# Turned maxima and first-layer ones as one-pass products; both row banks of a last-layer pair read in a row

## What was changed

The tile of the maxima becomes FP32R, and they are turned by a matrix product with an FP32R copy of the identity instead of `transpose`. In layer 0 the product that brings in the maxima takes an FP32R matrix of ones and FP32R rows, instead of an FP32 matrix of 1/128 and rows that were multiplied by 128. ScalarE makes the copy of the identity and GpSimd the ones at the start. In the last layer VectorE reads the second bank of a pair right behind the first, ahead of what else stands between them in its order.

```diff
--- before.py
+++ after.py
@@ -517,7 +517,8 @@
         scratch = sb("scratch", [P, 2, 2 * SQ])
         squared, rstd = scratch[:, 0, 0:SQ], scratch[:, 0, SQ:2 * SQ]
         row_max = sb("row_max", [P, 2, 8])
-        maxima = sb("maxima", [P, 4, P])
+        maxima = sb("maxima", [P, 4, P], F32R)
+        ones2, ident_r = sb("ones2", [P, P], F32R), sb("ident_r", [P, P], F32R)
         biased = sb("biased", [P, 2, SQ], BF16)
         probs = sb("probs", [P, RING, 2, 2, SQ])
         sums = sb("sums", [P, 2 * SQ])
@@ -528,7 +529,7 @@
         c_sq = c_rstd = kf
         nothing = biased[:, :, :].rearrange("p t q -> p (t q)")
         k_stack = ctx_n[:, :].rearrange("p (g n) -> p g n", g=SG)
-        shift0 = k_high[0:2, 0:NQ].bitcast(F32)
+        shift0 = k_high[0:2, 0:NQ]
         k_dram = {k: nc.dram_tensor(f"k_dram_{k}", [B, 4 * 2, HD * SG, SK], F32, kind="Internal").ap() for k in "x2"}
 
         def shift_rows(hp):
@@ -582,6 +583,7 @@
         zeros_made = sem("zeros_made")
         k_moved = [sem(f"keys_moved_{b}") for b in range(B)]
         q_lo_s = sem("low_parts_of_queries")
+        ones_made, ident_made = sem("ones_made"), sem("identity_made")
         chunks_added = sem("chunks_added")
         done = {"PE": sem("steps_by_tensor"), "ACT": sem("steps_by_scalar"), "DVE": sem("steps_by_vector"),
                 "Pool": sem("steps_by_gpsimd"), "SP": sem("steps_by_sync")}
@@ -721,12 +723,16 @@
             def turned_maxima(item):
 
                 g = item.args[0]
+                if g.n == 0:
+                    pe.wait_ge(ident_made, 1)
+                    pe.wait_ge(ones_made, 1)
                 pe.wait_ge(split_done, 2 * g.n + 2)
                 to = ps_t[:, 2 * (item.m % T_SLOTS), :]
                 heads = 1 if g.slot.layer == "0" else 2
                 for qt in range(2):
                     for j in range(heads):
-                        mm = pe.transpose(to[:, j * SQ + qt * P:j * SQ + (qt + 1) * P], maxima[:, 2 * qt + j, :], w("ident"))
+                        mm = pe.matmul(to[:, j * SQ + qt * P:j * SQ + (qt + 1) * P], maxima[:, 2 * qt + j, :], ident_r[:, :],
+                                       start=True, stop=True)
                 mm.then_inc(turn_full, 1)
 
             def turned_scores(item):
@@ -742,7 +748,7 @@
                 for c in range(2):
                     if s.layer == "0":
                         shift = shift0[:, of(s.b)].unsqueeze(1).to_broadcast([2, 2, SQ])
-                        pe.matmul(banks[c], w("mean")[0:2, :], shift, start=True, stop=False, tile_position=(0, 0))
+                        pe.matmul(banks[c], ones2[0:2, :], shift, start=True, stop=False, tile_position=(0, 0))
                         for i in range(2):
                             key = s.b * s.keys + (2 * c + i) * P
                             mm = pe.matmul(banks[c][:, i * SQ:(i + 1) * SQ], keys0[:, key:key + P], q0[:, of(s.b)],
@@ -986,9 +992,9 @@
                     src = row_max[:, g.n % 2, :].rearrange("p (t h) -> p t h", h=2)
                     whole = maxima[:, :, :].rearrange("p t (h r) -> p t h r", h=2)
                     high, low = whole[:, :, :, 0], whole[:, :, :, 1]
-                dve.tensor_copy(high.bitcast(F32R), src).then_inc(split_done, 1)
+                dve.tensor_copy(high, src).then_inc(split_done, 1)
                 dve.wait_ge(split_done, 2 * g.n + 1)
-                dve.tensor_tensor(low.bitcast(F32R), src, high, ALU.subtract).then_inc(split_done, 1)
+                dve.tensor_tensor(low, src, high.bitcast(F32), ALU.subtract).then_inc(split_done, 1)
 
             def step(s):
                 name, args, b = s.name, s.args, s.b
@@ -1090,9 +1096,11 @@
             for t in range(FIRST_TICK, LAST_TICK + 1):
                 for s in steps_at("DVE", t):
                     step(s)
-                if t in ROW_AT:
+                if t in ROW_AT and not (ROW_AT[t].group.slot.layer == "3" and ROW_AT[t].j == 1):
                     r = ROW_AT[t]
                     row(r)
+                    if r.group.slot.layer == "3":
+                        row(ROW_AT[t + 1])
                     if r.group.slot.layer in "0sx2" and r.qt == 1 and (r.group.slot.layer == "0" or r.hp == r.j == 1):
                         split(r.group, r)
                 if t in TURN_AT and TURN_AT[t].kind == "probs3":
@@ -1126,7 +1134,7 @@
                     g = item.args[0]
                     b = g.slot.b
                     if g.slot.layer == "0":
-                        ins = act.activation(shift0[:, of(b)], flat[0:2, 0:SQ], ACT.Identity, scale=float(P))
+                        ins = act.activation(shift0[:, of(b)], flat[0:2, 0:SQ], ACT.Identity)
                     else:
                         for hp in range(2):
                             to = q_tiles[shift_rows(hp), b, hp, g.g, :, :].rearrange("p j q -> p (j q)")
@@ -1221,6 +1229,7 @@
 
             act.preload_act_table_set("natural_log_exp_and_others")
             act.wait_ge(loaded, 16 * N_FIRST)
+            act.copy(ident_r[:, :], w("ident")).then_inc(ident_made, 1)
             for t in range(FIRST_TICK, LAST_TICK + 1):
                 for s in steps_at("ACT", t):
                     step(s)
@@ -1247,7 +1256,8 @@
                 ins.then_inc(done["Pool"], 1)
 
             pool.memset(nothing[:, :], 0.0).then_inc(zeros_made, 1)
-            pool.memset(maxima[:, :, :], 0.0)
+            pool.memset(ones2[:, :].bitcast(F32), 1.0).then_inc(ones_made, 1)
+            pool.memset(maxima[:, :, :].bitcast(F32), 0.0)
             pool.memset(v_s[:, :], 0.0)
             pool.memset(v_x[:, :], 0.0)
             pool.memset(k_tiles[:, 0, :, :, :].bitcast(F32), 0.0)
```

## The program it belongs to

```python
def layer0(q, ctx):                      # one head of 128
    s = (q @ Wq.T + bq) @ (ctx @ Wk.T + bk).T
    return softmax(s) @ (ctx @ Wv.T + bv) + q
def layer1(x, ctx):                      # 16 heads of 8
    x = norm(x + self_attention(x, bias=-slope * abs(i - j)) @ Wo.T + bo)
    x = norm(x + cross_attention(x, ctx) @ Wox.T + box)
    a, b = split(x @ w12.T + b12)
    return norm(x + (silu(a) * b) @ w3.T + b3)
def layer2(x, ctx):                      # 16 heads of 8
    x = x + cross_attention(norm(x), norm(ctx)) @ Wo.T + bo
    return x + silu(x @ W1.T + b1) @ W2.T + b2
def layer3(x, ctx, mask):                # 16 heads of 64
    s = where(mask, -inf, (x @ Wq + bq) @ (ctx @ Wk + bk).T / sqrt(128))
    return norm(softmax(s) @ (ctx @ Wv + bv) @ Wfc + bfc + x)
```

## The kernel as it stood

| what | us |
|---|---|
| time, median of 3 runs | 471.23 (470.8 to 471.64) |
| the profiled execution, its own time | 471.7 |
| its span in the profile | 469.7 |
| TensorE matmul busy (PE) | 408.8, 87% |
| TensorE weight load busy (PEld) | 236.3, 50% |
| VectorE busy (DVE) | 272.7, 58% |
| ScalarE busy (ACT) | 256.1, 55% |
| share of the chain of waits | PE 69%, DVE 14%, ACT 8% |

### Profiler output for the unedited kernel

The page is one execution under the profiler, slowest core; times in us unless marked ns, Lnnn a source line. Parts: engine busy times, 40 slices in busy tenths (PEclk is TensorE's granted clock), DMA queues, the critical chain, the costliest instruction groups (busy, mean ns, idle before and its releaser), DMA issues.

```text
span 469.7 us, 6638 instructions
## 1 busy us (share of the span) xinstructions
PE 408.8 (87%) x2309; PEld 236.3 (50%) x2310; DVE 272.7 (58%) x670; ACT 256.1 (55%) x444; POOL 37.5 (8%) x28
## 2 busy tenths in 40 slices
PE   6898889878889998798989898887879999999984
PEld 2466555654454555344555445544435555555452
DVE  5435555557768677425755657664336667467641
ACT  2215355655656667564657567457446365566641
POOL 9932003200000000000000000000000000000000
PEclk9989889999999999999999999999989999999998
DMA  8603410161321050015000100000000000000000
GB/s 308 282 1 91 125 52 2 37 147 46 61 33 45 17 78 1 0 47 92 1 0 1 45 1 1 2 0 1 0 1 0 2 1 1 0 12 2 1 1 11
DMA packets 8896, 18.23 MB, mean 39 GB/s; under 512 B 1552, under 2 KB 6672, under 8 KB 8208
## 3 DMA queue, kind: packets, MB, share of 16 engines
q1 hardware_dynamic: 8864, 17.81, 14.6%
HBM read 11.12 MB, written 2.36 MB: 29 GB/s over the span
## 4 chain that ended last, share of the span: by engine, by line
PE 69%; DVE 14%; ACT 8%; issue 6%; DMA 2%; SPq 1%; DVEq 0%; ACTq 0%
PE ps_o L833 8%; PE ps_r L718 6%; PE ps_r L715 6%; PE ps_t L888 6%; PE ps_o L905 5%; PE ps_t L752 5%; DVE row_max L944 4%; PE ps_t L806 3%; PE ps_t L801 3%; PE ps_g L866 3%; PE ps_t L729 2%; PE ps_g L849 2%; PE ps_t L774 2%; PE ps_t L786 2%; PE ps_g L874 2%
## 5 line engine op out<-in xcount | busy, mean ns | idle before, releaser
L944 DVE TENSOR_REDUCE row_max<-ps_r 128x1 f32<-128x512 f32 x132 | 88.1, 686 | 28.8 <-PE ps_r L718 23.4
L718 PE MATMUL ps_r<-k_tiles,q_tiles 128*128 128x512 f32 (+1 forms) x192 | 85.3, 459 | 18.5 <-DVE row_max L944 8.1
L1119 ACT ACTIVATE probs<-ps_t 128x1024 f32<-128x1024 f32 x66 | 67.2, 1018 | 39.8 <-PE ps_t L752 30.9
L1219 ACT ACTIVATE probs<-biased,neg_max 128x512 f32<-128x512 f32 x64 | 46.2, 722 | 42.5 <-DVE neg_max L958 42.3
L718 PEld LDWEIGHTS ps_r<-k_tiles,q_tiles 128*128 128x128 f32 x192 | 35.9, 188 | 53.0 <-DVE row_max L944 25.8
L752 PE MATMUL ps_t<-q_tiles,k_tiles 128*128 128x512 f32 x160 | 54.6, 422 | 0.2 <-ACT probs L1119 0.2
L958 DVE CUSTOM_DVE_ANT_0 biased<-ps_r,neg_mask 128x512 f32<-128x512 f32 x64 | 42.2, 686 | 19.1 <-PE ps_r L715 18.3
L888 PEld LDWEIGHTS ps_t<-w_sb,probs 128*128 128x128 f32 x256 | 28.0, 140 | 22.3 <-issue 12.1
L888 PE MATMUL ps_t<-w_sb,probs 128*128 128x128 f32 x256 | 34.2, 277 | 3.8 <-ACT probs L1219 3.3
L948 DVE CUSTOM_DVE_ANT_0 biased<-ps_r,dist_b 128x256 bf16<-128x256 f32 x64 | 25.6, 422 | 19.2 <-PE ps_r L718 16.9
L752 PEld LDWEIGHTS ps_t<-q_tiles,k_tiles 128*128 128x128 f32 x160 | 29.7, 189 | 10.9 <-issue 2.9
(11 more groups left out here) (153 smaller groups left out, 600.3 us busy)
## 6 DMA issues: line engine op xcount, KB each, us to landing
w_sb<-rest_w SPq DMA_DIRECT2D x1, 4224.0 KB, 16.8
k_tiles<-k_dram_x SPq DMA_DIRECT2D x16, 128.0 KB, 5.3
q_tiles<-hidden SPq DMA_DIRECT2D x32, 64.0 KB, 2.0
k_tiles<-k_dram SPq DMA_DIRECT2D x16, 128.0 KB, 4.8
q_tiles<-hidden SPq DMA_DIRECT2D x8, 128.0 KB, 3.3
k_tiles<-ctx_n SPq DMA_DIRECT2D x4, 256.0 KB, 3.9
w_sb<-early_w SPq DMA_DIRECT2D x1, 832.0 KB, 6.6
ctx_sb<-ctx_t SPq DMA_DIRECT2D x1, 512.0 KB, 4.7
```

Of the source, the lines that this page charges most:

```text
L718: pe.matmul(to[:, 0:s.keys], q_tiles[:, s.b, r.hp, g.g, r.j, q], k_tiles[:, s.b, r.hp, g.g, 0:s.keys], start=True, stop=True).then_inc(row ...
L944: dve.tensor_reduce(to, src[:, 0:SK], AX.X, ALU.max, negate=True).then_inc(row_free, 1)
L1119: ins = act.activation(to.rearrange("p c j q -> p (c j q)"), flat, ACT.Exp)
L1219: act.activation(probs3[:, u.n % 3, :], biased3[:, u.n % 2, :], ACT.Exp, bias=neg_max3[:, u.n % 16:u.n % 16 + 1], scale=-1.0, accum_out=ro ...
```

## A guess before measuring

The prediction took TensorE to bound the kernel where the change acts. Its terms, 2.3 (ones product) + 0.2 (maxima) + 1.5 (VectorE's order) = 4.0 us, gave 467.2 us, with a range of 463.0 to 470.6 us.

## On the chip

New time over old: 0.9877, so faster.

| what | us |
|---|---|
| before, median of 4 runs | 471.44 (470.8 to 473.31) |
| after, median of 4 runs | 466.43 (463.87 to 467.01) |
| ratio after to before | 0.9877, interval 0.983 to 0.9924 |
| the profiled execution after, its own time | 463.87 |
| its span in the profile | 461.9 |

The interval excludes 1: the change is faster, by 1.2%.

What follows compares the result with a forecast made beforehand.

Steps and rivals of the forecast that it cites:

- TensorE bounds the kernel there: Where the change acts, TensorE is busy 87% of the span and holds 69% of the chain of waits.
- The ones product, 2.3 us: First layer, 18 to 30 us: eight one-pass products save about 8 x 0.31 = 2.5 us, counted as 2.3 us.
- The maxima, held back by the weight load, 0.2 us: Turned maxima: the weight load stays the limit at 0.11 us per product, so all 26 groups gain 0.2 us.
- The rival: Turned maxima: a load that hides gives 5 us, of which some 4 would stay: 463.5 us; no chance given.
- VectorE's order, 1.5 us: Last layer: with both bank reads together TensorE starts up to 1.5 us earlier, at only a few places; 1.5 us counted.
- the steady part gains nothing: Last layer's steady part: the reads already follow each other closely, so the new order helps at only a few places.
- The way to a slower kernel: Second read delays one batch's glue 0.7 us at a dozen steps, turned groups' loads 45 ns longer: 473 us; slower 0.07.

## Review

### Why the prediction was right, and where a term was off

The main cause of the gain is VectorE's order in the last layer: 5.1 of the 8.0 us at equal clock. (A time at equal clock is read off a straight line through the times of 59 runs against their mean granted TensorE clock, 3.2 us for each 0.01; it is good to about a microsecond.) With that part alone the kernel took 466.0 us against 472.6 us, and the idle time of TensorE's matmuls for VectorE's reads (L958 before) fell from 6.4 to 1.4 us between 309 and 380 us. The first layer's ones product gave 2.9 us, the one-pass maxima nothing at equal clock.

The forecast was 467.2 us, made of 2.3 us for the ones, 0.2 us for the maxima and 1.5 us for the order; 466.43 us was measured, ratio 0.9877.

- **TensorE bounds the kernel there.** Held: it has 71% of the chain after. Work taken from it in the first layer (2.5 us) and idle time taken from it in the last layer (5.0 us) reached the end, as 2.9 and 5.1 us.
- **The ones product, 2.3 us.** Right in size: with this part alone, 467.51 against 472.6 us, 2.9 us at equal clock. Its working had two errors that cancel. The records of one FP32 product were counted as two products (there are four products of 1.05 to 1.09 us, not eight of half that), and a one-pass product was priced at 0.235 us, where it takes 0.42 to 0.47 us here, between FP32 products. Why it takes longer here wasn't tested. Eight times 0.31 and four times 0.63 us are both 2.5 us.
- **The maxima, held back by the weight load, 0.2 us.** The forecast said that each turned product loads 128 columns of weights and that this load, not the streaming, sets its pace. Right, and by that mechanism, at equal clock. Alone the one-pass maxima changed nothing beyond the noise (ratio 1.0032, interval 0.9986 to 1.0077), and four of them take 0.40 us in a row where four transposes took 0.44 us. With 66 columns of weights for 128 and the same 128 streamed, four took 0.24 us, the load 137 ns for 190 ns, and the kernel 461.15 us, some 3 us less than the whole change at equal clock. The rival, a load that hides behind the streaming and so a gain of 5 us, fell. In the Trainium skill, page TensorE: Matmul & The Clock Gate, section LDWEIGHTS (loading the stationary operand), a load takes about its columns divided by 1.2 in ns; as an estimate, that is 107 ns for 128 columns and 55 ns for 66. As a pace the traces agree within a tenth: 2.59 us for 24 products of one column are 108 ns each, 0.40 us for four turned maxima 100 ns and, with 66 columns, 0.24 us for four 60 ns. The record of one load lasts longer, 190 and 137 ns.
- **VectorE's order, 1.5 us.** This is the step that failed, in size: 5.1 us at equal clock. The forecast read one place, in the query biases of the last layer, and took the 1.5 us that VectorE's second read comes late there for what TensorE could gain at most. But TensorE had other products to do meanwhile, and its matmuls idled only 0.19 us for that read. The wait summed over the stretch wasn't read. Before, the matmuls idled five times there for VectorE's reads (L958): 2.00, 1.91 and 1.67 us, then only 0.60 and 0.19 us among the query biases (before the products at 369.08 and 374.94 us). The large ones are before the products at 334.66, 342.74 and 353.09 us. There the second read stood behind a scaling of the layer ahead's attention (L1007), behind a feed-forward bias and a scaling of the last layer's values (L1072, L1020), and behind such a scaling again, which itself had waited 2.18 us for ScalarE's turned reciprocals:

```profile
352.00 0.42 DVE L1020 TENSOR_TENSOR attn<-ps_o,recip_turned 128x256 f32<-128x256 f32 x1 [2.18 <-ACT recip_turned L1185]
352.34 0.68 DVE L958 CUSTOM_DVE_ANT_0 biased<-ps_r,neg_mask 128x512 f32<-128x512 f32 x1
```

After, one is left, of 1.40 us before the products at 332.07 us; it was of 2.00 us before (334.66 us), and the 0.60 us between them is the step that stood between the two reads there. The large waits came ahead of the place that was read. The forecast that the steady part gains nothing held: behind 380 us the matmuls idled 0.5 us for these reads before and 0.3 us after.
- **The way to a slower kernel**, named at 473 us: steps of the other batch delayed by 0.7 us each, and longer loads in each turned group. It didn't come. The bias now waits behind the second read (363.52 and 365.62 us in the trace after), but TensorE has the next pair's products to do meanwhile, and with the order alone the kernel gains 5.1 us where 5.0 us of idle time went. The loads did get longer, 190 for 143 ns, and four turned maxima took no longer.

That the total came out within 1 us of the forecast is partly luck: at equal clock the change gives 8.0 us, twice the 4.0 us forecast, and as far as the record shows a lower clock took back the rest. The four runs of after had a mean granted clock of 0.974, where a profiled run of before had 0.982 (the others beside it have no clock on record) and 21 of the 26 later ones 0.975 to 0.985. In the next comparison the same kernel, at 0.981 in the mean, was at 462.99 us against 472.16 us.

Whether the one-pass maxima themselves lower the clock stays open, but the runs point that way, and then their term, 0.2 us of gain, has the wrong sign. The 22 runs of kernels with them have a mean clock of 0.974, the 44 without them 0.980. On one chip the ten runs with the maxima alone had 0.970 and a median of 474.92 us, against 0.977 and 472.6 us in the 19 runs of before. On the other, the whole change had 0.981 and 462.99 us, and with the transposes put back 0.992 and 460.63 us. Against it stands that the kernel before, which doesn't have them either, ranges from 0.961 to 0.992, and that its seven runs beside the whole change had 0.978, less than the whole change. Part of the difference also lies in the last 12 us, where it costs little: there the whole change had 0.74 and the kernel with the transposes put back 0.98 in their traces. No run shows how the maxima would do it.

### What to carry to other kernels

Before a one-pass product is counted as a gain, look at what paces it: with 128 columns to stream and 128 to load, the load did here, and narrower weights helped (0.24 us for 0.40 us). Where an engine frees two buffers that another waits for together, put both reads ahead of whatever stands between them, and price it by the sum of that wait over the whole stretch, not by one instance. Compare runs at the same granted clock before a difference of one per cent is divided among causes, and compare the clocks too, as a part may act through them: here the kernel without its one-pass maxima was the faster one as it ran (460.63 against 462.99 us).

### What the runs showed of the hardware

- The time of this kernel follows the granted clock by 3.2 us for each 0.01 of its mean. In each trace the clock falls from its upper to its lower level (2.4 to 1.2 GHz) for stretches of 3 to 7 us, in places that differ from trace to trace: at 28, 46, 60 and 344 us before, with TensorE busy for 3.85 to 4.00 of 4 us, at 52, 98 and 260 us after. The same four products took 3.35 us in one and 1.91 us outside it. Near the end, where TensorE is busy half of the time, a clock of 0.76 in place of 0.98 over 12 us cost 0.5 us.
- A weight load of 128 FP32R columns sets a pace of 0.10 us per product and lasts 190 ns; 66 columns set 0.06 us and 137 ns. The load of an FP32 `transpose` of 128 columns lasts 143 ns and yet the pace is no faster (0.11 us).
- A one-pass product of 512 columns between FP32 products takes 0.42 to 0.47 us on the chain, against 0.235 us among its like (0.47 us for two of L752).
